# First attention: two heads side by side in 64 partitions each, with 64-row score products

## The diff under test

q and k are held for both heads in one tile, head A in partitions 0 to 63 and head B in 64 to 127, high and low parts in tiles of their own. The evacuations write all 128 partitions in one instruction, the copies of k are left out, and a score is three products over 64 rows, the two heads taking turns on the two halves of the array's rows. The scores of both heads now wait for the exponentials of both heads of the unit before. The MLP's temporary tiles are laid over other buffers.

```diff
-        k0_hi, k0_lo = ([[sb(f"{n}{x}{i}", [P, 2, B, P], F32R) for i in range(2)] for x in "AB"] for n in ("k0h", "k0l"))
-        q0_pairs = [sb(f"q0{x}", [P, 2, 2, B, P], F32R) for x in "AB"]
-        q0_sb = [[q0_pairs[x][:, i] for i in range(2)] for x in range(2)]
+        k0_hi, k0_lo, q0_hi, q0_lo = ([sb(f"{n}{i}", [P, 2, B, P], F32R) for i in range(2)] for n in ("k0h", "k0l", "q0h", "q0l"))
...
-            def double_k(p):
-
-                for part, ready in ((k0_hi, k0_hi_ready), (k0_lo, k0_lo_ready)):
-                    sp.wait_ge(ready, p + 1)
-                    for x in range(2):
-                        own, other = slice(64 * x, 64 * x + 64), slice(64 * (1 - x), 64 * (1 - x) + 64)
-                        sp.dma_start(part[x][p % 2][other].bitcast(F32), part[x][p % 2][own].bitcast(F32)).then_inc(k_dup_in[p % 2], 16)
...
                     wait(act, s0_done, 4 * (p - 1))
-                    for x in range(2):
-                        rows = slice(64 * x, 64 * x + 64)
-                        if kind == "q0":
-                            ins = act.activation(flat4(q0_sb[x][p % 2])[rows], bank[rows], ACT.Identity, bias=rwb[rows, p:p + 1])
-                        else:
-                            ins = act.activation(flat4(k0_hi[x][p % 2][:])[rows], bank[rows], ACT.Copy, scale=0.125)
-                    ins.then_inc(q0_hi_ready if kind == "q0" else k0_hi_ready, 1)
+                    if kind == "q0":
+                        act.activation(flat4(q0_hi[p % 2][:]), bank[:], ACT.Identity, bias=rwb[:, p:p + 1]).then_inc(q0_hi_ready, 1)
+                    else:
+                        act.activation(flat4(k0_hi[p % 2][:]), bank[:], ACT.Copy, scale=0.125).then_inc(k0_hi_ready, 1)
...
-                    dve.wait_ge(q0_hi_ready if kind == "q0" else k0_hi_ready, p + 1)
-                    for x in range(2):
-                        rows, other = slice(64 * x, 64 * x + 64), slice(64 * (1 - x), 64 * (1 - x) + 64)
-                        if kind == "q0":
-                            q = flat4(q0_sb[x][p % 2])
-                            ins = dve.scalar_tensor_tensor(q[other], bank[rows], rwb[rows, p:p + 1], q[rows].bitcast(F32),
-                                                           ALU.add, ALU.subtract)
-                        else:
-                            ins = dve.scalar_tensor_tensor(flat4(k0_lo[x][p % 2][:])[rows], bank[rows], 0.125,
-                                                           flat4(k0_hi[x][p % 2][:])[rows].bitcast(F32), ALU.mult, ALU.subtract)
-                    ins.then_inc(q0_ready if kind == "q0" else k0_lo_ready, 1)
+                    if kind == "q0":
+                        dve.wait_ge(q0_hi_ready, p + 1)
+                        dve.scalar_tensor_tensor(flat4(q0_lo[p % 2][:]), bank[:], rwb[:, p:p + 1], flat4(q0_hi[p % 2][:]).bitcast(F32),
+                                                 ALU.add, ALU.subtract).then_inc(q0_ready, 1)
+                    else:
+                        dve.wait_ge(k0_hi_ready, p + 1)
+                        dve.scalar_tensor_tensor(flat4(k0_lo[p % 2][:]), bank[:], 0.125, flat4(k0_hi[p % 2][:]).bitcast(F32),
+                                                 ALU.mult, ALU.subtract).then_inc(k0_lo_ready, 1)
...
             def scores0(s):
                 p, b = divmod(s, 2)
                 pe.wait_ge(q0_ready, p + 1)
-                pe.wait_ge(k_dup_in[p % 2], 64 * (p // 2 + 1))
-                for x in range(2):
-                    if s:
-                        pe.wait_ge(exp0_done, 2 * (s - 1) + x + 1)
-                    for it in range(2):
-                        o, q = SB[x][:, L * it:L * it + L], q0_sb[x][p % 2][:, it, b, :]
-
-                        pe.matmul(o, q, k0_lo[x][p % 2][:, :, b, :], start=True, stop=False)
-                        ins = pe.matmul(o, q, k0_hi[x][p % 2][:, :, b, :], start=False, stop=True)
-                    ins.then_inc(s0_done, 1)
+                pe.wait_ge(k0_lo_ready, p + 1)
+                if s:
+                    pe.wait_ge(exp0_done, 2 * s)
+                for it in range(2):
+                    for q, k in ((q0_hi, k0_lo), (q0_lo, k0_hi), (q0_hi, k0_hi)):
+                        for x in range(2):
+                            rows = slice(64 * x, 64 * x + 64)
+                            ins = pe.matmul(SB[x][:, L * it:L * it + L], q[p % 2][rows, it, b, :], k[p % 2][rows, :, b, :],
+                                            start=k is k0_lo, stop=q is q0_hi and k is k0_hi)
+                            if it == 1 and q is q0_hi and k is k0_hi:
+                                ins.then_inc(s0_done, 1)
```

More of the change, by code:

```diff
@@ L193, in build @@
         xn, hT = probsT[0][0], probsT[1][0]
-        hT_hi, hT_lo = (q0_sb[0][i].rearrange("p k b l -> p k (b l)") for i in range(2))
+        hT_hi, hT_lo = (q0_hi[i][:].rearrange("p k b l -> p k (b l)") for i in range(2))
         spare, spare_at = v0_sb[:].rearrange("p b c v -> p (b c v)"), 0
@@ L217, in build @@
         gelu = [from_spare(2, B * P) for _ in range(2)]
-        g_hi, g_lo = ([part[x][i][:].rearrange("p k b l -> p k (b l)") for x in range(2) for i in range(2)] for part in (k0_hi, k0_lo))
+        g_hi, g_lo = ([part[:].rearrange("p k b l -> p k (b l)") for part in parts] for parts in (k0_hi + k0_lo, q0_lo))
+        g_lo += [z_hi[:], z_lo[:]]
         out_bias = u_raw
@@ L226, in build @@
         shift_in = [sem(f"shift_in{i}") for i in range(2)]
-        k_dup_in = [sem(f"k_dup_in{i}") for i in range(2)]
         (x_in, u_in, small_in, ctx_in, out_bias_in, stored, const, split_hi_act, split_hi_dve, split_lo_dve, split_lo_pool,
@@ L386, in _ @@
             load(len(SPLIT_AHEAD) - 2)
-            double_k(0)
             load(1)
@@ L391, in _ @@
             sp.dma_start(c_raw[:], d["ctxT"]).then_inc(ctx_in, 16)
-            double_k(1)
             load(2)
             for s in range(UNITS):
-                p, b = divmod(s, 2)
-                if b == 1 and p + 2 < PAIRS:
-                    double_k(p + 2)
                 load(len(SPLIT_SELF.get(s, [])))
```

## What the kernel has to compute

```python
q, k, v = jnp.split(w_heads, 3, axis=1)           # w_heads: W_qkv z + W_inj u
q = q.reshape(bsz, 16, 64, qlen)
k = k.reshape(bsz, 16, 64, klen)
v = v.reshape(bsz, 16, 64, klen)
rq = q + r_w_bias[None, :, :, None]
score = jnp.einsum('bndi,bndj->bnij', rq, k) * SCALE      # sum over 64
prob = jax.nn.softmax(score, axis=-1)
attn_vec = jnp.einsum('bnij,bndj->bndi', prob, v)
```

## The kernel as it stood

| | |
|---|---|
| time, median of 2 runs | 273.76 us (273.73 to 273.79) |
| the profiled execution's own time | 272.73 us |
| its span on the slowest core | 270.6 us |
| granted TensorE clock, cores | 0.981 to 1.000 of full |
| TensorE matmul busy | 250.1 us (92%) |
| VectorE busy | 213.3 us (79%) |
| ScalarE busy | 200.7 us (74%) |
| GpSimd busy | 97.7 us (36%) |
| chain that ended last | PE 39%, DVE 36%, ACT 11%, issue 9%, DMA 4% |
| the k copies | 32 DMA issues of 128 KB, 2.2 to 2.5 us each to landing |

### One profiled run, no edit

The page is one execution under the profiler, slowest core; times in us unless marked ns, Lnnn a source line. Parts: engine busy times, 40 slices in busy tenths (PEclk is TensorE's granted clock), DMA queues, the critical chain, the costliest instruction groups (busy, mean ns, idle before and its releaser), DMA issues.

```text
span 270.6 us, 5660 instructions; the slowest of 8 cores (268.3 to 270.6 us)
## 1 busy us (share of the span) xinstructions
PE 250.1 (92%) x1902; PEld 225.9 (83%) x1902; DVE 213.3 (79%) x465; ACT 200.7 (74%) x509; POOL 97.7 (36%) x82
## 2 busy tenths in 40 slices
PE   6897987999899979899999999999979999999896
PEld 5776765878788867588989999999969999998795
DVE  1597799999999998756947888895857899986632
ACT  4686997789888985765797777977657799965580
POOL 1344554334233445152552322444424345520100
PEclk9799999999999999999999999999979999999999
DMA  5888252549964272262474523355342446700001
GB/s 143 283 221 231 73 200 50 191 96 143 110 199 117 61 236 96 80 136 98 159 229 161 154 81 100 136 163 153 116 154 80 156 148 175 109 0 4 0 2 39
DMA packets 12636, 34.38 MB, mean 127 GB/s; under 512 B 1632, under 2 KB 3392, under 8 KB 12608
## 3 DMA queue, kind: packets, MB, share of 16 engines
q1 hardware_dynamic: 12176, 32.45, 43.0%
q10 hardware_dynamic: 432, 1.57, 2.4%
HBM read 29.54 MB, written 0.28 MB: 110 GB/s over the span
## 4 chain that ended last, share of the span: by engine, by line
PE 39%; DVE 36%; ACT 11%; issue 9%; DMA 4%; SPq 1%; ACTq 0%; DVEq 0%
PE bank L146 10%; PE bank L148 9%; PE bank L147 9%; DVE pA L836 5%; DVE short_lo L709 4%; PE bank L1145 3%; DVE nmaxA L823 3%; DVE pTA L747 3%; DVE nmaxB L823 2%; ACT v_sb L647 2%; DMA raw<-in_w 2%; PE bank L1064 2%; PE bank L1055 2%; DVE k0lB L725 2%; DMA u_raw<-in_u 2%
## 5 line engine op out<-in xcount | busy, mean ns | idle before, releaser
L433 POOL TENSOR_TENSOR short_lo<-raw,short_hi 128x576 fp32r<-128x576 f32 (+1 forms) x34 | 48.3, 1422 | 67.3 <-ACT short_hi L493 67.2
L433 POOL TENSOR_TENSOR long_lo<-raw,long_hi 128x576 fp32r<-128x576 f32 x17 | 25.6, 1505 | 43.4 <-ACT long_hi L493 43.3
L493 ACT ACTIVATE short_hi<-raw 128x1024 fp32r<-128x1024 f32 (+1 forms) x34 | 34.2, 1010 | 3.1 <-DMA raw<-in_w_halves 1.6
L647 ACT ACTIVATE v_sb<-bank,c_nmax 128x129 f32<-128x129 f32 x64 | 23.0, 365 | 14.2 <-DVE c_nmax L896 13.9
L457 POOL TENSOR_TENSOR pB<-pB,rsumB 128x512 f32<-128x512 f32 x16 | 18.0, 1124 | 30.8 <-DVE rsumB L832 30.8
L709 DVE TENSOR_TENSOR short_lo<-raw,short_hi 128x448 fp32r<-128x448 f32 (+1 forms) x34 | 25.3, 745 | 3.4 <-ACT short_hi L493 2.9
L146 PE MATMUL bank<-q0A,long_hi 128*128 128x256 f32 x64 | 20.9, 326 | 2.5 <-DVE v_sb L737 2.2
L836 DVE TENSOR_SCALAR pA<-pA,rsumA 128x256 f32<-128x256 f32 x32 | 22.3, 741 | 0.0
L799 DVE TENSOR_SCALAR v_sb<-v_sb,c_rsum 128x128 f32<-128x128 f32 x64 | 21.4, 376 | 1.1
L588 ACT ACTIVATE pA<-bank,nmaxA 128x256 f32<-128x256 f32 x32 | 14.8, 468 | 8.8 <-DVE nmaxA L823 8.6
L523 ACT ACTIVATE k_sb<-bank,small 128x256 f32<-128x256 f32 x32 | 13.4, 474 | 9.9 <-PE bank L148 9.8
(11 more groups left out here) (167 smaller groups left out, 908.3 us busy)
## 6 DMA issues: line engine op xcount, KB each, us to landing
raw<-in_w SPq DMA_DIRECT2D x47, 512.0 KB, 4.2
raw<-in_w_halves SPq DMA_DIRECT2D x4, 256.0 KB, 5.2
k0hA<-k0hA SPq DMA_DIRECT2D x8, 128.0 KB, 2.2
k0hB<-k0hB SPq DMA_DIRECT2D x8, 128.0 KB, 2.3
k0lA<-k0lA SPq DMA_DIRECT2D x8, 128.0 KB, 2.4
k0lB<-k0lB SPq DMA_DIRECT2D x8, 128.0 KB, 2.5
v_sb<-shift_dram ACTq DMA_DIRECT2D x2, 512.0 KB, 5.4
u_raw<-in_out_biases SPq DMA_DIRECT2D x6, 128.0 KB, 7.7
```

The costliest lines, as they stand in the source:

```text
L433: pool.tensor_tensor(lo[:, cut], raw_of(piece)[:, cut], hi[:, cut].bitcast(F32), ALU.subtract).then_inc(split_lo_pool, 1)
L493: act.activation(hi[:, cut], raw_of(piece)[:, cut], ACT.Copy).then_inc(split_hi_act, 1)
L647: ins = act.activation(cp[u % 3][:, b, :], SB[u % 2][:, 256 * b:256 * b + P + 1], ACT.Exp, bias=c_nmax[:, u % 3, b:b + 1], accum_out=c_sum ...
```

## A guess before measuring

The prediction took VectorE to pace the first attention, with TensorE the tighter limit after the change: 273.8 us, less 7.1 (3.8 products + 3.3 idle time), plus 1 given back, is 267.7, put at 267.5 us, range 263 to 273.

## Measured

Faster: a run takes 3.5% less time than it did.

The changed kernel takes 264.04 us against 273.80 us, a ratio of 0.965 (95% interval 0.962 to 0.968): 9.8 us faster. The profiled execution took 263.68 us, its longest span is 261.9 us on core 3.

What follows compares the result with a forecast made beforehand.

Steps and rivals of the forecast that it cites:

- VectorE sets the pace and TensorE follows close behind; afterwards TensorE does: First attention: VectorE busy 83.3 of 89 us, TensorE 81.7; after the change TensorE, some 4.9 us per unit, is the tighter limit.
- The idle time of TensorE, 3.3 us ahead of projections: First attention: TensorE idles 3.3 us for the bank the second evacuation held; most of that ends.
- The row halves run at once, and six pairs save 3.8 us over eight full products: First attention's scores on TensorE: six overlapping pairs take 0.72 us per unit against 0.96 us, saving 3.8 us over sixteen units.
- The copies of k are issued far ahead and count nothing: Copies of k, dropped by the change: issued far ahead, so their removal was counted as no gain.
- The joint wait for both heads' exponentials and the later maximum give back 1 us: First attention: scores wait for both heads' exponentials, first maximum starts some 0.24 us later; perhaps 1 us lost.
- The other side: halves that don't overlap, 278 us: Scores: twelve products take 1.44 us, 7.7 us more on TensorE less 3.3; about 278 us; slower by over 2% 0.09.

## Looking back

### Why the prediction was right, and where its sum was wrong

The forecast was 267.5 us, 6.3 us faster, with a range of 263 to 273; it came out at 264.04 us, 9.8 us faster. The direction and the range held, and so did the account of who paces what. The sum did not: the products were given the wrong sign, the copies were put at nothing, TensorE's waits were counted too small, and the loss from the joint wait doesn't show.

The main cause of the gain is that q0 and k0 are evacuated in one instruction per engine instead of two of 64 partitions each, and that this took VectorE off the path. With the halves put back on both engines the kernel took 271.7 us instead of 264.0, with VectorE's alone 270.7 us. So in the changed kernel the evacuations are worth 7.7 us, against 9.8 for the whole change, and VectorE's part alone is worth 6.6.

- *VectorE sets the pace and TensorE follows close behind; afterwards TensorE does.* Right. TensorE waited 7.0 us between 17 and 106 us of the kernel before, 6.6 of them for VectorE, and doesn't wait between 17 and 97 us after the change. Then VectorE waits for TensorE, 5.7 us.
- *The idle time of TensorE, 3.3 us ahead of projections, is what it gives back.* The mechanism was right and the term too small. Waits for transposed probabilities (2.2 us) and for q's low part ahead of the scores (1.1 us) were for VectorE too, and went as well. All of TensorE's waits for VectorE in the stretch, 6.6 us, would have been nearer. That VectorE's halves alone cost 6.6 us again is in part chance: there the waits for it come to 4.9 us, and the time from the first to the last score grows by more than the waits.
- *The row halves run at once, and six pairs save 3.8 us over eight full products.* This step failed. They do run at once, a pair every 0.12 us, but the six pairs of a unit took 0.91 us instead of 0.72, and the products on either side pay for the change of shape too. With eight full products, each head waiting for its own exponentials, and all the rest of the change the kernel took 262.6 us, 1.5 us less: the new products save nothing. Only 0.7 us of the 1.5 are found between the first and the last score. The kernel before had given a sign of it: where its full score products came behind those of the values, which run two by two on half of the columns each, the first took 0.22 us and not 0.12.
- *The copies of k are issued far ahead and count nothing.* This step failed too. It holds for 24 of the 32: with those put back the time was 263.9 us. All 32 cost 3.3 us, since the first eight delay a weight piece from which ScalarE, and so the second unit's exponentials and the scores behind them, must wait: on the slowest core the piece was issued 2.7 us later, took 2.2 us longer to land, and TensorE stood idle for 2.3 us. What counts for a transfer is also what it stands in front of.
- *The joint wait for both heads' exponentials and the later maximum give back 1 us.* Nothing of it shows as a wait: TensorE has none for an exponential left. VectorE does wait, 5.7 us for scores, on time that it has to spare. No run undid the joint wait alone.
- *The other side: halves that don't overlap, 278 us.* With the twelve products issued head by head the kernel took 267.6 us. Even then three products of one head ran together with three of the other, and the twelve took 1.25 us, not 1.44.

Undone one at a time in the changed kernel, the parts are worth 7.7 us (evacuations), 3.3 (copies) and -1.5 (products), together 9.5 us, against 9.8 measured. They need not add up: on the two cores with the longest waits a part of the copies' 3.3 us came from a lower granted clock (0.56 between 24.1 and 28 us on the slowest), which the kernel before didn't have between 17 and 106 us. That the forecast came as near as 3.5 us was luck in part: the products were put 5.3 us too high and the copies 3.3 us too low, and these two errors stood on opposite sides.

### What to carry to other kernels

Where an engine paces a stretch, sum all of the waits that another has for it, not those of the one instruction that changes; here taking work off the pacing engine ended them together, and the next engine's work became the floor. Packing two heads in the partitions paid by halving the instructions that read the result, even though the products gained nothing. A block of half-height products should be long, since its borders cost; a longer block wasn't tried. Small transfers at the start, ahead of weights in the same queue, were dear here (3.3 us with all 32), and the 24 later ones were free.

### What the runs showed of the hardware

- An instruction over 64 partitions took as long as one over 128: on VectorE 756 and 694 ns for 64x512 elements, 740 and 680 ns for 128x512.
- A change of the array's shape costs about 0.1 us on each side, to or from 64 rows and from 64 columns: starts 0.33 us apart where 0.23 are usual at 512 columns, 0.22 where 0.12 are usual at 256.
- Products on different halves of the rows overlap without being listed in turn: with head A's six ahead of head B's six, three products ran alone, then three pairs, then three alone, by their number A's last three together with B's first three. Why not all six overlap wasn't tried.
- With all 32 copies put back, two cores had a single stretch of 2.3 us without a product, and behind it the granted clock fell, to 0.56 on average over 3.9 us on one and 0.51 over 3.5 us on the other. From the first to the last score these cores took 82.1 and 82.3 us instead of 78.2: 3.9 us or more for a wait of 2.3.
